# Full turns of an angle rounded into int32 by ScalarE, and gate products moved behind the scan

## The diff under test

ScalarE now writes the four products of a channel and its four angles (in turns) as int32, into `turns`, instead of as f32 into `phi`; its pass that added the constant is gone. VectorE forms the angle again, in four passes of 512 elements, and takes the int32 value off in the same pass. `phi` and `turns` have one buffer each, and `cv` is kept until `av_r` has read it, so that `av_poly` writes into `pol`. The sign of the angle turns, and with it the scale of the sine. In steps 1 and 2 of a tile the first two of the four gate products go from ahead of `av_scan` to behind it, the second two from there to the end of the step.

```diff
             def av_r(e, G):
                 b = G % 2
+                oc = G % 8
                 e.wait_ge(a_t, G + 1)
-                e.scalar_tensor_tensor(out=phi[b][:], in0=tb[:], scalar=MAGIC,
-                                       in1=phi[b][:], op0=ALU.subtract,
-                                       op1=ALU.subtract).then_inc(v_r, 1)
+                if G:
+                    e.wait_ge(a_sc, G)
+                for m in range(MM_):
+                    i = e.scalar_tensor_tensor(out=phi[:, m * T:(m + 1) * T],
+                                               in0=cv_sb[b][:],
+                                               scalar=col(th_sb, oc * 4 + m),
+                                               in1=turns[:, m * T:(m + 1) * T],
+                                               op0=ALU.mult, op1=ALU.subtract)
+                i.then_inc(v_r, 1)
...
             def av_poly(e, G):
-                e.tensor_tensor(out=cv_sb[b][:], in0=cv_sb[b][:], in1=pol[:],
-                                op=ALU.mult)
+                e.tensor_tensor(out=pol[:], in0=cv_sb[b][:], in1=pol[:], op=ALU.mult)
...
             def a_vector(e):
-                    if tail and oc in (1, 2):
-                        av_u(e, t - 1, 4 * (oc - 1))
-                        av_u(e, t - 1, 4 * (oc - 1) + 1)
                     if oc == 6 and t + 1 < NT:
                         av_den(e, t + 1)
                     if 0 <= g < NG:
                         av_scan(e, g)
                     if tail and oc in (1, 2):
-                        av_u(e, t - 1, 4 * (oc - 1) + 2)
-                        av_u(e, t - 1, 4 * (oc - 1) + 3)
+                        av_u(e, t - 1, 4 * (oc - 1))
+                        av_u(e, t - 1, 4 * (oc - 1) + 1)
...
                         av_yg(e, g - 1)
                     if tail and oc == 0:
                         av_sarg(e, t - 1)
+                    if tail and oc in (1, 2):
+                        av_u(e, t - 1, 4 * (oc - 1) + 2)
+                        av_u(e, t - 1, 4 * (oc - 1) + 3)
...
             def aa_z(e, G):
                 if G >= 2:
                     e.wait_ge(v_poly, G - 1)
+                    e.wait_ge(v_r, G - 1)
...
             def aa_phi(e, G):
                 e.wait_ge(v_cv, G + 1)
+                if G:
+                    e.wait_ge(v_r, G)
                 for m in range(MM_):
-                    e.activation(out=phi[b][:, m * T:(m + 1) * T], in_=cv_sb[b][:],
-                                 func=AF.Copy, scale=col(th_sb, oc * 4 + m))
+                    i = e.activation(out=turns[:, m * T:(m + 1) * T], in_=cv_sb[b][:],
+                                     func=AF.Copy, scale=col(th_sb, oc * 4 + m))
+                i.then_inc(a_t, 1)
                 if G:
                     e.wait_ge(v_poly, G)
                 e.activation(out=pol[:], in_=cv_sb[b][:], func=AF.Identity,
                              scale=col(w012, 2), bias=col(w012, 1)).then_inc(a_pol, 1)
-                e.drain()
-                e.activation(out=tb[:], in_=phi[b][:], func=AF.Copy, bias=MAGIC) \
-                    .then_inc(a_t, 1)
```

More of the change, by code:

```diff
@@ L317, in build_nc @@
             g_bf = [sb(f"g_bf{i}", (128, T), BF16, SA) for i in range(2)]
-            phi = [sb(f"phi{i}", (128, MM_ * T), F32, SA) for i in range(2)]
+            phi = sb("phi", (128, MM_ * T), F32, SA)
             tb = sb("tb", (128, MM_ * T), F32, SA)
+            turns = sb("turns", (128, MM_ * T), I32, SA)
             SC = [sb(f"SC{i}", (128, 8 * T), BF16, SA) for i in range(2)]
@@ L609, in av_poly @@
                 e.wait_ge(a_pol, G + 1)
-                e.tensor_tensor(out=cv_sb[b][:], in0=cv_sb[b][:], in1=pol[:],
-                                op=ALU.mult)
+                e.tensor_tensor(out=pol[:], in0=cv_sb[b][:], in1=pol[:], op=ALU.mult)
                 e.drain()
                 e.wait_ge(p_rp, G + 1)
-                e.scalar_tensor_tensor(out=g_bf[b][:], in0=cv_sb[b][:],
+                e.scalar_tensor_tensor(out=g_bf[b][:], in0=pol[:],
                                        scalar=col(w012, 0), in1=psRp[:],
@@ L763, in aa_sincos @@
                 e.wait_ge(v_r, G + 1)
-                e.activation(out=tb[:], in_=phi[b][:], func=AF.Abs)
+                e.activation(out=tb[:], in_=phi[:], func=AF.Abs)
                 if G >= 2:
                     e.wait_ge(p_w, G - 1)
-                e.activation(out=SC[b][:, MM_ * T:], in_=phi[b][:], func=AF.Sin,
-                             scale=-TWOPI)
+                e.activation(out=SC[b][:, MM_ * T:], in_=phi[:], func=AF.Sin,
+                             scale=TWOPI)
                 e.drain()
```

## The computation

```python
# per batch row: l = 4096 rows, D = 1024, K = 32 heads of H = 32 channels, M = 4 angles a channel
z = conv4(h @ in_proj_w)                  # causal, depthwise, 4 taps
x_val, x_gate, s_raw = z[..., :D], silu(z[..., D:2*D]), z[..., -K:]
p_w = exp(clip(score_scale * s_raw, -20, 20)) * time_weight
phi = x_val[..., None] * theta            # (l, K, H, M)
poly = w[0] + w[1] * x_val - w[2] * x_val**2
re, im = cumsum(p_w * poly * cos(phi)), cumsum(p_w * poly * sin(phi))    # over the rows
re, im = re / cumsum(p_w), im / cumsum(p_w)
rs = rsqrt(mean of re**2 + im**2 over a head + 1e-5)
y = (re * rs * ns[:128]) @ W_re + (im * rs * ns[128:]) @ W_im
x = x + ga * ((y * x_gate) @ out_proj_w)
# then a second norm and a quantized feed-forward part (1024 -> 4096 -> 1024), not touched here
```

## The kernel as it stood

| what | number |
|---|---|
| time, median of 3 runs | 3051.11 us (3049.4 to 3051.48) |
| profiled execution: its time, and the span of its slowest core | 3047.03 us, 3045.4 us |
| spans of the 8 cores | 3024.2 to 3045.4 us |
| busy share of the span: TensorE, VectorE, ScalarE, GpSimd | 74%, 67%, 56%, 18% |
| chain that ended last: TensorE, VectorE, ScalarE, DMA | 53%, 13%, 11%, 7% |

### Profiler output for the unedited kernel

The page is one execution under the profiler, slowest core; times in us unless marked ns, Lnnn a source line. Parts: engine busy times, 40 slices in busy tenths (PEclk is TensorE's granted clock), DMA queues, the critical chain, the costliest instruction groups (busy, mean ns, idle before and its releaser), DMA issues.

```text
span 3045.4 us, 30916 instructions; the slowest of 8 cores (3024.2 to 3045.4 us)
## 1 busy us (share of the span) xinstructions
PE 2249.5 (74%) x8778; PEld 919.0 (30%) x8778; DVE 2052.4 (67%) x2985; ACT 1695.4 (56%) x1774; POOL 539.8 (18%) x666
## 2 busy tenths in 40 slices
PE   5846677676786767767677540049999999999998
PEld 0212233232232223333333210014434344443433
DVE  0238768776777777776876727787767767676763
ACT  0158887887877878778787604623232333323231
POOL 0014452432422415223253000000000000000000
PEclk8868789887887888888888765569999999999999
DMA  9600102002011020110100147403333333333232
GB/s 255 225 32 0 36 0 75 10 4 81 1 39 46 0 76 9 28 57 0 56 1 18 38 129 255 162 9 75 71 82 66 91 66 89 68 75 81 63 84 52
DMA packets 212054, 198.31 MB, mean 65 GB/s; under 512 B 171880, under 2 KB 172025, under 8 KB 207790
## 3 DMA queue, kind: packets, MB, share of 16 engines
q1 hardware_dynamic: 208942, 185.98, 22.6%
q0 software_dynamic: 2944, 10.36, 1.4%
HBM read 125.33 MB, written 33.57 MB: 52 GB/s over the span
## 4 chain that ended last, share of the span: by engine, by line
PE 53%; DVE 13%; ACT 11%; DMA 7%; DVEq 6%; issue 5%; ACTq 3%; SPq 2%; POOL 1%; POOLq 0%
PE psH L1404 15%; PE psO L1421 15%; PE psZg L901 5%; DVE So L634 4%; PE psQ L932 4%; DMA xmid<-xr 3%; PE psZv L882 3%; PE psH L1407 3%; ACT sq L798 2%; PE psR L283 2%; DMA wst<-w1T 2%; PE psZg L893 1%; ACT hbf L725 1%; DVEq L626 1%; DVEq L604 1%
## 5 line engine op out<-in xcount | busy, mean ns | idle before, releaser
L1404 PE MATMUL psH<-w1q,q1f 128*128 128x512 bf16 x2048 | 489.7, 382 | 1.1 <-ACT iar L1360 1.1
L1421 PE MATMUL psO<-w2q,q2f 128*128 128x512 bf16 x2048 | 454.4, 380 | 9.5 <-DMA q2f<-q2h 9.5
L1367 ACT ACTIVATE h_act<-psH,cB 128x1024 bf16<-128x1024 f32 x128 | 142.6, 1114 | 478.3 <-PE psH L1407 471.4
L489 POOL TENSOR_SCALAR dg<-identb,wcv_sb 128x128 f32<-128x128 bf16 x256 | 319.2, 1261 | 40.9 <-DVEq L417 24.5
L932 PE MATMUL psQ<-sq,gs_sb 128*32 128x512 bf16 x512 | 187.2, 532 | 172.6 <-ACT sq L798 172.6
L634 DVE TENSOR_TENSOR_SCAN So<-mask,psm 128x2063 bf16<-128x2063 bf16 x64 | 285.3, 4458 | 9.0
L1421 PEld LDWEIGHTS psO<-w2q,q2f 128*128 128x128 bf16 x2048 | 195.7, 98 | 247.3 <-issue 19.2
L901 PE MATMUL psZg<-zg,dg 128*128 128x512 f32 x512 | 258.3, 650 | 13.7 <-POOLq L482 13.7
L478 POOL COPY zv<-halo 128x3 f32<-128x3 f32 x64 | 95.8, 1497 | 961.2 <-ACT zg L752 961.2
L1404 PEld LDWEIGHTS psH<-w1q,q1f 128*128 128x128 bf16 x2048 | 182.4, 98 | 243.2 <-issue 56.4
L764 ACT ACTIVATE tb<-phi 128x2048 f32<-128x2048 f32 x64 | 121.9, 1905 | 144.1 <-DVE phi L592 144.1
(11 more groups left out here) (188 smaller groups left out, 3496.5 us busy)
## 6 DMA issues: line engine op xcount, KB each, us to landing
wmh<-wmod SPq DMA_DIRECT2D x16, 1536.0 KB, 24.3
x_sb<-x SPq DMA_DIRECT2D x32, 512.0 KB, 6.0
xr<-x SPq DMA_DIRECT2D x64, 256.0 KB, 3.2
xmid<-xr SPq DMA_DIRECT2D x64, 256.0 KB, 3.4
wst<-w1T SPq DMA_DIRECT2D x16, 1024.0 KB, 5.4
wst<-w2T SPq DMA_DIRECT2D x16, 1024.0 KB, 6.1
x_sb<-xmid SPq DMA_DIRECT2D x32, 512.0 KB, 3.8
out<-x_sb SPq DMA_DIRECT2D x32, 512.0 KB, 3.0
```

The source lines that it names most:

```text
L489: i = e.tensor_scalar(out=dg_sb[G % 2][:, d * 128:(d + 1) * 128], in0=ident[:], scalar1=wcv_sb[:, (8 + oc) * 4 + d: (8 + oc) * 4 + d + 1], ...
L1367: e.activation(out=h_act[:, p * D:(p + 1) * D], in_=psY[:, (p % 2) * D:(p % 2) * D + D], func=AF.Gelu, scale=col(cB[u % 4], 13))
L1404: e.matmul(ph, q1f[:, fc * 128:(fc + 1) * 128], w1q[:, fc * FF + n0:fc * FF + n0 + 512], start=(fc == 0), stop=False)
L1421: i = e.matmul(ph, q2f[:, fc * 128:(fc + 1) * 128], w2q[:, fc * D + nn * 512:fc * D + (nn + 1) * 512], start=(fc == 0), stop=(fc == 31))
```

## Forecast, written ahead of the run

The prediction took the attention steps to be bound by waits passing between VectorE, ScalarE and TensorE. It summed 77 + 32 - 11 = 98 us off 3051.11, giving 2953 us, range 2910 to 2995.

## On the chip

Faster: a run takes 3.8% less time than it did.

The changed kernel takes 2931.62 us (median of 4 runs, 2923.74 to 2958.38) against 3051.3 us before in the same session: 119.7 us less, ratio 0.9623 with a 95% interval of 0.9562 to 0.9685. The profiled execution took 2929.34 us, its slowest core (core 3) 2927.8 us. In the run of 2958.38 us the cores of one die show a granted clock of 0.859 to 0.863, the others 0.872 to 0.877.

What follows compares the result with a forecast made beforehand.

Steps and rivals of the forecast that it cites:

- the moved gate products: Attention steps: the scan fills VectorE's wait for TensorE's row scales; 11 us for each of seven tiles, 77 us gained.
- ScalarE's lost pass: Quiet attention steps: ScalarE loses a 1911 ns pass; about 1 us stays in some 32 steps, 32 us gained.
- VectorE's longer passes: Angle on VectorE: four passes for one, 0.7 us more a step, lost in 16 residual-transfer steps, 11 us.
- The strongest case against: VectorE's four angle passes: mixed int32 and f32 slow each to 1.5 us, time about 3190 us; slower overall given 0.05.
- Single buffers: Angle and turns: one buffer each adds no wait, as ScalarE makes sine and cosine before the next chunk's turns.

## Looking back

### Why the direction was right and the shares of the two parts were not

The forecast was 2953 us (2910 to 2995), 98 us less: 77 from the moved gate products, 32 from ScalarE's lost pass, 11 lost to VectorE's longer passes. The kernel took 2931.62 us, 119.7 less. The main cause of the gain is that two engines of nearly equal load were both relieved where they held each other up: VectorE (busy for 749 of the 1000 us from 400 to 1400) no longer stands for the row scales, and ScalarE (801) has a pass less in every step. Beside a kernel before of 3057.25 us the one with the move alone took 2997.86 (ratio 0.978) and the one with the new turns alone 2989.14 (ratio 0.9757), about half of the gain each; from first scan to last they give 58.2 and 59.7 us, and both together 121.7.

- **The wait that the move takes off.** The forecast read from VectorE's wait ahead of the gate products that the scan could be done in it, and this held: with the move alone steps 1 and 2 of a tile (from one scan to the next) fell from 31.41 to 20.06 us and from 24.63 to 21.57, 14.4 us for each of seven tiles, where 11 had been counted. In the changed kernel these products wait for nothing.
- **What the forecast left out of the move.** It took the two steps by themselves. With the move alone steps 3 and 4 of each tile became 6.2 us longer, and the net was 58.2 us between the first scan and the last, not 77. VectorE, no longer held in step 1, ran on until the residual adds and stood there for TensorE's output projection: 31.4 us in five tiles, where before it stood there for transfers alone. In one such step it stood 5.34 us, and the projection followed a wait of 6.07 us of TensorE for ScalarE's squares. A wait removed from one engine came back in part at the next meeting with the slower one.
- **ScalarE's pass: the term that was mis-sized most.** The forecast gave 1 us of the 1.91 in 32 of the 64 steps, 32 us, on the ground that VectorE is nearly as full. Putting a ScalarE pass of the same size back into the changed kernel cost 94 us (92.7 from first scan to last), 1.5 us for each of 64 steps. It counts in the steps of the tail too, since TensorE's row scales and projection come behind ScalarE's squares: with the turns alone the step that waits for the row scales fell from 31.41 to 25.05 us with the products in their old place. The first tile, which has no tail, fell from 155.2 to 144.3 us.
- **VectorE's four passes.** Forecast at no more than 3.0 us for the four in place of 2.3, and 11 us lost in all, in 16 steps. The size was right: the four take 2.89 us together, 0.59 more than the one pass before. The number of steps that pay for it was not. One pass of the same 2048 elements in their place, with one factor for all four angles, takes 2.35 us, and the kernel took 34.5 us less: 0.54 us in each of 64 steps, since VectorE sets the pace of most steps once ScalarE's pass is gone. Three more instructions for the same elements thus cost 0.54 us, 0.18 each. The Trainium skill, "VectorE: DVE Perf Modes", section "The TRN2 errata", gives (N+151)/0.96 ns for an f32 `tensor_tensor` add of N elements, by which four passes of 512 are an estimated 2.76 us and one of 2048 2.29. The one pass before agrees (2297 ns); the four, at 2.89, took 0.13 us more.
- **The strongest case against did not come.** It was that int32 beside f32 would slow each VectorE pass to 1.5 us. The passes took 782 ns, where the all-f32 pass of the convolution takes 753. ScalarE's write of int32 costs what its write of f32 cost, 709 ns.
- **Single buffers.** That one buffer each for angle and turns would add no wait was argued from the order of work; VectorE's angle passes stood 1.5 us in all 49 steps of the window, and before them no engine is named as waited for; ScalarE's writes of the turns stood 0.0 us.

The errors partly cancelled: too much for the move (77 against 58), too little for the net of the turns (32 - 11 = 21 against 60). In the forecast's three terms, from first scan to last and as far as these kernels part them: the move gave 58.2 us, the new turns with a ScalarE pass put back lost 29.2 of it, and without that pass there were 92.7 more, where 77, 11 and 32 had been forecast. That the sum came within 22 us of the measured time is in part luck.

Two things that changed with the time are not separated by any run. The granted clock of TensorE on core 0, from 400 to 1400 us, was 0.84 of full speed before and 0.87 after (0.85 with either part alone), means over stretches at both of its levels, while TensorE's busy time in that window rose from 710 to 773 us. And VectorE's convolution waited less for GpSimd, as told below. What either adds to the gain stays open.

### What to carry to other kernels

When two engines hand work to each other every step and both are busy most of the time (here 75% and 80%), work taken off either counts, and relieving one hands the pace to the other: here a pass of 1.9 us a step on ScalarE was worth 94 us, and then 0.54 us a step on VectorE 34.5, its whole length in all 64 steps. Before pricing a removed wait, follow the freed engine to its next meeting with the others; it may stand there for what it saved. A product that only a later stage needs belongs behind the work whose operands are already there.

### What the runs showed of the hardware that was not expected

GpSimd's small copies and its 128x128 products change their time a good deal with what VectorE does meanwhile, though their own code is the same. Groups of the whole run, core 0, before and after:

```profile
L489 POOL TENSOR_SCALAR dg<-identb,wcv_sb 128x128 f32<-128x128 bf16 x256 | 319.2, 1261 | 40.9 <-DVEq L417 24.5 <-issue 16.5
L478 POOL COPY zv<-halo 128x3 f32<-128x3 f32 x64 | 95.8, 1497 | 961.2 <-ACT zg L752 961.2
```

```profile
L490 POOL TENSOR_SCALAR dg<-identb,wcv_sb 128x128 f32<-128x128 bf16 x256 | 208.8, 831 | 41.1 <-DVEq L418 24.6 <-issue 16.5
L479 POOL COPY zv<-halo 128x3 f32<-128x3 f32 x64 | 23.3, 364 | 1044.7 <-ACT zg L760 1044.7
```

The copy of three columns took 1497 ns on the mean before and 364 after, the product of 128x128 1261 and 831 (1651 with the gate products moved alone, 1593 with a ScalarE pass put back). Timeline of the kernel before:

```profile
968.73 2.28 DVE L592 SCALAR_TENSOR_TENSOR phi<-tb,phi 128x2048 f32<-128x2048 f32 x1
969.41 1.64 POOL L478 COPY zv<-halo 128x3 f32<-128x3 f32 x1 [14.73 <-ACT zg L752]
971.00 0.18 POOL L478 COPY zg<-halo 128x3 f32<-128x3 f32 x1
```

The first copy ends when VectorE's pass does (971.01 and 971.05), and the next, of the same size, takes 0.18 us. The Trainium skill, "SBUF — State Buffer", section "Who interferes with whom", says that a VectorE instruction with two SBUF inputs contends with a GpSimd instruction that reads SBUF, and calls the pair of ports that they share "an exclusive lock". These rows agree.

The products show the same. Beside VectorE's scan one takes as long as the scan (timeline with the gate products moved alone):

```profile
1009.04 4.46 DVE L634 TENSOR_TENSOR_SCAN So<-mask,psm 128x2063 bf16<-128x2063 bf16 x1
1009.35 4.55 POOL L489 TENSOR_SCALAR dg<-identb,wcv_sb 128x128 f32<-128x128 bf16 x1
```

Sorted by the VectorE instruction that each overlapped most, 16 of the 256 products before ran beside the scan and took 4.55 us on the mean, 27 beside the multiplication of the scan's operands (2.29 us) and took 2.46, and 49 beside nothing and took 0.60; 21 beside a gating product, one of whose inputs lies in PSUM, took 0.60 too. After, none ran beside the scan, 4 beside that multiplication, and 107 beside the passes of 512 elements, at 0.84 us. With one pass of 2048 in place of the four, 47 ran beside it, at 2.0 us, and all products took 261 us against 209. So both the length of VectorE's instruction and the one that a product happens to meet count. VectorE's convolution, which follows GpSimd's work, waited 17.1 us for it from 400 to 1500 us before, and 2.5 after.
